# Expert tiles of the second layer: down products three tiles behind the gate products

### Which function is being tuned?

```python
def _L1_ffn_ref(hidden_states, router_w, e_bias, gate_up_proj, down_proj, ...):
    TOP_K = 4
    E, I = (16, 192)
    x = hidden_states.reshape(-1, orig_shape[-1])          # 2048 x 512
    ...
    combine = jnp.zeros((T, E), x.dtype).at[jnp.arange(T)[:, None], topk_idx].add(topk_w)
    def step(acc, xs):
        gu_w, d_w, c = xs
        gu = x @ gu_w.T
        g, u = jnp.split(gu, 2, axis=1)
        y = jax.nn.silu(g) * u @ d_w.T
        return (acc + c[:, None] * y, None)
    routed, _ = jax.lax.scan(step, jnp.zeros_like(x), (gate_up_proj, down_proj, combine.T))
    shared = ...
    return (routed + shared).reshape(orig_shape)
```

### Which lines change?

The down products, with the turning of h and the store, follow the gate products by three tiles (LAG = 3) instead of one. h has four buffers, two in each row slot of x. GpSimd's gathers run ROWS + LAG - 1 = 6 tiles ahead of its scatter-adds instead of 3: six gathers are issued first (the fifth and sixth when tiles 0 and 1 have been turned), then gather j+6 stands before scatter-add j. Row buffers (4) and y buffers (2) are as before. After the last gate product three tiles' down products are left.

```diff
-    ROWS, LISTS = 4, 8
+    ROWS, LISTS, LAG = 4, 8, 3
...
-        h = [x[:, ROWS + 7 + i, 0:W] for i in range(2)]
+        h = [x[:, ROWS + 7 + i // 2, i % 2 * W:(i % 2 + 1) * W] for i in range(LAG + 1)]
...
-                for j in range(ROWS):
+                for j in range(ROWS + LAG - 1):
                     gather(j)
                 for j in range(n_tiles):
-                    if j + ROWS < n_tiles and j:
-                        gather(j + ROWS - 1)
+                    if j + ROWS + LAG - 1 < n_tiles:
+                        gather(j + ROWS + LAG - 1)
                     add(j)
-                    if j + ROWS == n_tiles:
-                        gather(n_tiles - 1)
...
-                before, now = None, expert(0)
-                gate(0, now)
-                turn_rows(1)
-                for j in range(1, n_tiles):
-                    before, now = now, expert(j)
-                    turn_h(j - 1)
-                    gate(j, now)
+                experts = {}
+                for j in range(n_tiles + LAG):
+                    if j < n_tiles:
+                        experts[j] = expert(j)
+                    if j >= LAG:
+                        turn_h(j - LAG)
+                    if j < n_tiles:
+                        gate(j, experts[j])
                     if j + 1 < n_tiles:
                         turn_rows(j + 1)
-                    go_down(j - 1, before)
-                turn_h(n_tiles - 1)
-                go_down(n_tiles - 1, now)
+                    if j >= LAG:
+                        go_down(j - LAG, experts.pop(j - LAG))
...
-                copy_xT(0)
-                silus(0)
-                copy_xT(1)
-                for j in range(1, n_tiles):
-                    silus(j)
+                for j in range(n_tiles + LAG):
+                    if j < n_tiles:
+                        silus(j)
                     if j + 1 < n_tiles:
                         copy_xT(j + 1)
-                    store(j - 1)
-                store(n_tiles - 1)
+                    if j >= LAG:
+                        store(j - LAG)
...
-                    if j >= 2:
-                        v.wait_ge(h_turned, j - 1)
-                    nc.vector.tensor_tensor(h[j % 2], silu[j % 2], bank[j % 2][:, W:2 * W], ALU.mult).then_inc(h_ready, 1)
+                    if j > LAG:
+                        v.wait_ge(h_turned, j - LAG)
+                    nc.vector.tensor_tensor(h[j % (LAG + 1)], silu[j % 2], bank[j % 2][:, W:2 * W], ALU.mult).then_inc(h_ready, 1)
...
-                multiply(0)
-                for j in range(1, n_tiles):
-                    copy_hT(j - 1)
-                    multiply(j)
-                copy_hT(n_tiles - 1)
+                for j in range(n_tiles + LAG):
+                    if j >= LAG:
+                        copy_hT(j - LAG)
+                    if j < n_tiles:
+                        multiply(j)
```

More of the change, by code:

```diff
@@ L1691, in turn_h @@
                     for c, (o, w) in enumerate(parts):
-                        last = nc.tensor.transpose(bank[5][0:w, c * P:(c + 1) * P], h[j % 2][:, o:o + w], pg.ident)
+                        last = nc.tensor.transpose(bank[5][0:w, c * P:(c + 1) * P], h[j % (LAG + 1)][:, o:o + w], pg.ident)
                     last.then_inc(h_turned, 1)
```

### Where does the old version spend its time?

The page is one execution under the profiler, slowest core; times in us unless marked ns, Lnnn a source line. Parts: engine busy times, 40 slices in busy tenths (PEclk is TensorE's granted clock), DMA queues, the critical chain, the costliest instruction groups (busy, mean ns, idle before and its releaser), DMA issues. The chain is left out here.

```text
span 1647.7 us, 18950 instructions
## 1 busy us (share of the span) xinstructions
PE 1346.8 (82%) x5735; PEld 808.7 (49%) x5735; DVE 513.0 (31%) x1356; ACT 404.3 (25%) x688; POOL 649.0 (39%) x611
## 2 busy tenths in 40 slices
PE   0147999599999999990699899789659999999996
PEld 0026776254554545540455577556325555555553
DVE  7875773011111111114410466465401111111110
ACT  3632321011111111111534111223013333233331
POOL 4320577333333333324330334036514555445443
PEclk9977999799999999995899899789869999999998
DMA  9106410299999999964430000652175555555543
GB/s 377 69 1 260 153 61 1 74 337 381 362 380 367 370 385 362 387 205 161 167 144 0 13 1 1 275 154 76 39 192 94 92 101 95 92 97 92 98 77 45
DMA packets 91021, 273.29 MB, mean 166 GB/s; under 512 B 26780, under 2 KB 29596, under 8 KB 77360
## 3 DMA queue, kind: packets, MB, share of 16 engines
q1 hardware_dynamic: 60448, 217.90, 35.2%
q0 software_dynamic: 30496, 54.43, 17.7%
HBM read 223.91 MB, written 52.64 MB: 168 GB/s over the span
## 5 line engine op out<-in xcount | busy, mean ns | idle before, releaser
L1682 PE MATMUL bank<-e_gate_up,x_res 128*128 x632 | 221.3, 494 | 0.8 <-ACT x_res L1728 0.8
L1643 POOL DMA_INDIRECT out<-x_res,e_entries x79 | 124.4, 1574 | 215.3 <-ACT x_res L1740 146.1
L1411 POOL DMA_INDIRECT total<-e_y,e_targets x64 | 91.8, 1435 | 193.8 <-ACT e_y L1507 184.0
L1702 PE MATMUL bank<-e_down,x_res 96*128 x316 | 152.5, 606 | 14.5 <-DMA e_down<-in_down 13.9
L1456 PE MATMUL bank<-e_gate_up,e_xT 128*64 128x352 f32 x1024 | 159.4, 464 | 0.7 <-ACT e_xT L1498 0.7
L499 PE MATMUL bank<-r_xnT,s_gate_up 128*128 128x256 f32 (+2 forms) x640 | 150.8, 395 | 7.3 <-DVE x_res L531 7.3
L1682 PEld LDWEIGHTS bank<-e_gate_up,x_res 128*128 128x128 f32 x632 | 116.0, 194 | 65.9 <-issue 4.7
L499 PEld LDWEIGHTS bank<-r_xnT,s_gate_up 128*128 128x128 f32 (+2 forms) x640 | 114.9, 183 | 39.1 <-issue 12.0
L508 PE MATMUL bank<-s_down,s_hT 128*128 128x512 f32 (+2 forms) x256 | 122.1, 618 | 10.2 <-DVE s_hT L526 10.2
L624 POOL DMA_INDIRECT list<-r_entries,r_slots x96 | 94.9, 988 | 87.9 <-DVE r_entries L847 59.8
L1456 PEld LDWEIGHTS bank<-e_gate_up,e_xT 128*64 128x64 f32 x1024 | 79.8, 138 | 82.8 <-issue 56.9
(11 more groups left out here) (274 smaller groups left out, 1853.5 us busy)
## 6 DMA issues: line engine op xcount, KB each, us to landing
e_gate_up<-in_gate_up SPq DMA_DIRECT2D x64, 1408.0 KB, 9.3
e_down<-in_down SPq DMA_DIRECT2D x32, 1024.0 KB, 12.5
e_down_rest<-in_down_rest SPq DMA_DIRECT2D x32, 384.0 KB, 14.0
e_gate_up<-in_gate_up SPq DMA_DIRECT2D x16, 768.0 KB, 16.3
total<-xa_zeros SPq DMA_DIRECT2D x32, 256.0 KB, 8.8
rows<-r_normed SPq DMA_DIRECT2D x32, 256.0 KB, 3.0
e_down<-in_down SPq DMA_DIRECT2D x16, 384.0 KB, 14.0
x_res<-in_x SPq DMA_DIRECT2D x4, 1024.0 KB, 9.0
```

The source lines that it names most:

```text
L1411: nc.gpsimd.indirect_dma_start(out=dram[f"total0_{e}"], out_offset=bass.IndirectOffsetOnAxis(ap=targets[i][:, e:e + 1], axis=0), in_=y[i][ ...
L1643: nc.gpsimd.indirect_dma_start(out=total, out_offset=bass.IndirectOffsetOnAxis(ap=entries[:, j, 0:1], axis=0), in_=y[j % 2], in_offset=Non ...
L1682: last = nc.tensor.matmul(bank[j % 2][:, 0:2 * W], xT[j % 2][:, k, :], gate_up[:, bass.ds(e * (KC * 2 * W) + k * 2 * W, 2 * W)], start=(k ...
L1702: last = nc.tensor.matmul(bank[6 + j % 2][:], hT[0:w, c, :], down[:, bass.ds(e * (NP * D) + c * D, D)], start=(c == 0), stop=(c == NP - 1))
```

### How fast was the old version?

| what | value |
|---|---|
| time before, median of 3 runs | 1654.49 us (1652.21 to 1656.41) |
| profiled execution, its time | 1649.46 us |
| profiled execution, its span | 1647.7 us |
| TensorE busy over the span | 1346.8 us (82%) |
| GpSimd busy over the span | 649.0 us (39%) |
| TensorE gate products of these tiles (L1682) | 221.3 us |
| TensorE down products of these tiles (L1702) | 152.5 us |
| GpSimd scatter-adds of these tiles (L1643) | 124.4 us busy, 215.3 us idle before them |
| GpSimd gathers of these tiles (L1629) | 82.6 us busy, 26.2 us idle before them |

### What was expected?

The prediction took late-arriving rows to hold up TensorE in the second layer's expert tiles. It summed -24 - 4 + 5 = -23 us, with 1 or 2 back: 1654.5 - 22 = 1632 us, range 1623 to 1642.

### What happened to the run time?

Change in run time: -1.7%.

The kernel with the change took 1628.06 us (median of 4 runs, 1621.62 to 1632.2), the kernel before beside it 1655.45 us (4 runs, 1652.21 to 1657.54): a ratio of 0.9831, 95% interval 0.9806 to 0.9857. The profiled execution of after took 1632.2 us.

A forecast was written before the change was run, and what follows sets the result against it.

The forecast's parts named there:

- late rows: Second layer's expert tiles: rows reach TensorE late, so 73 steps take 386.3 us instead of 362.1; 24 us lost.
- the loop of scatter, gather and turning: GpSimd gathers tile m+4 only after scatter-add of tile m; TensorE turns those rows the moment they land, without slack.
- held scatters: First scatter of every expert waits for earlier ones to land, comes 1 to 2 us late and holds TensorE up.
- the last gather: Rows of the last gate product are gathered last; about 6 of the 24 us are lost before that product.
- leftover waits: Waits expected to remain after the change, taking back 1 or 2 us of the predicted gain.
- the start: Up to the sixth gate product: gate products three and four move into the wait for down weights; 4 us gained.
- the end: Three down products are left, paced by two y buffers and the scatters' landings; about 5 us more than before.
- The rival: Stores wait for scatters through two y buffers, ScalarE delays TensorE, 18 us stay: about 1660 us; chance of slower 0.04.
- the three terms: Steps between sixth and last gate product -24 us, start -4, end +5; sum -23 us.

### Why was the prediction right?

The main cause of the gain is that each gather of rows is issued one step of TensorE earlier before its use. With this alone, the down products left one tile behind, the kernel took 1628.74 us against 1660.43 us before (ratio 0.9817), as fast as the whole change (0.9831); with the three-tile lag of the down products alone it took 1658.17 us (0.9983, interval 0.9955 to 1.001).

- That TensorE needs 4.96 us for a tile and lost the rest to late rows: borne out. From the sixth to the last gate product it took 386.05 us before (the prediction's 386.3 mixed the starts of two views that lie 0.2 us apart) and 361.98 after, which is 73 steps of 4.96 us. Before, 28 of these steps were longer than 5.0 us; after, none was.
- That the loop of scatter, gather and turning had no slack: borne out. Before, a gather landed 4.0 us after its issue and TensorE turned the rows 4.2 us after it; after the change they land after 4.1 us and are turned after 9.1 us (medians). One reading on the way was wrong: the prediction took the gather issued at 1404.66 to land just when TensorE turned its rows, at 1409.16. It landed after 3.7 us, 0.8 us earlier, and TensorE did not wait for it.
- That the late steps come from held scatters, that is, from scatters that wait until those of earlier experts have landed: right for about half of the loss. The prediction put 18 of the 24 us on them and 6 on the last gather. Of the 28 late steps before (longer than 5.0 us), one is that of the last gather (6.0 us). Twelve stand behind a scatter that left over 0.3 us later than the usual 0.82 us after its store; together they are 11.8 us over 4.96 us each. The other 15, 6.2 us in all, stand behind scatters that left within 0.3 us of the usual time, and there the gather itself landed only after 4.1 to 5.1 us. One of these in the kernel before (start us, us, engine, line, operation [idle before <-releaser]):

```profile
1261.63 1.58 POOL L1643 DMA_INDIRECT out<-x_res,e_entries  x1 [2.04 <-ACT x_res L1740]
...
1263.52 1.05 POOL L1629 DMA_INDIRECT x_res<-rows,e_entries  x1 [0.31 <-issue]
...
1268.67 0.66 PE L1670 MATMUL bank<-const,x_res 128*128 128x128 f32 x4 [0.73 <-DMA x_res<-rows,e_entries]
```

The scatter waited only for ScalarE's store, and the rows still came 5.1 us after the gather's issue. With the lag alone both kinds are there too: 13 late steps behind held scatters (16.3 us) and 25 behind the others (10.5 us). In one of the 13, a scatter's landing let the next scatter go 1.2 us late, and TensorE turned the rows behind it 1.4 us late. One step more of lead covers both kinds, and the sum of the prediction did not need the split, as it was taken from the length of the 73 steps. The shares are read from the traces; no run took the scatters' waits away.

- That held scatters come only 1 to 2 us late and their effect would vanish: the effect vanished fully, though the size was a little low. Scatters after the change come up to 2.4 us late (a gap of 7.32 us between two scatters where a step is 4.96), within the 5 us of slack. The 1 or 2 us that the prediction kept for leftover waits were not there.
- That the start gains 4 us and the end loses 5: measured 4.75 and 5.14. These two are all that the lag did here, and they nearly cancel. Without it the first down product waits 16.6 us for weights at the start, which then takes 46.17 us instead of 39.16; with it the down products of four tiles instead of two follow the last gate product, and the end takes 22.83 us instead of 16.66.
- The rival, that two y buffers pass the scatters' waits on to TensorE: not seen. ScalarE's store waits for a scatter twice, 4.7 us in all, both after the last gate product, where the prediction had counted them in the longer end.
- The time: 1632 us was forecast and 1628.06 measured. The sum of the three terms, -23, is -23.7 in the traces. The medians differ by 27.4 us, with an interval of about 24 to 32; what makes up the few us beyond the stage is not settled. The time at which the stage begins differed by up to 9 us between the profiled executions (1197.22 to 1206.43), over the same code.

### What carries over to other kernels?

Where a prefetch is issued by an engine that also waits in order for results, count the time from the prefetch's issue, behind that wait, to its use, and compare it with the measured landing, the late ones too: here 4.2 us of time against 4.0 us of landing (median) passed on late issues and late landings alike, and one step more hid them all. Before a pipeline is deepened in several ways at once, ask which of them gives the lead; here moving the gathers alone did all, with two buffers of h and a lag of one tile. A deeper lag pays at the end what it gains at the start: here 5.1 and 4.8 us.

### What did the runs show of the hardware?

- An indirect gather of up to 128 rows (256 KB) took 4.0 to 4.3 us from issue to landing (medians of the five profiled kernels) and an accumulating scatter of the same size 4.7 to 4.8. The Trainium skill, "DMA: Bandwidth & Descriptors", section "Anatomy of one DMA — SWDGE (gpsimd) path", has a fit of 2.0 us plus bytes / 436e3 per DMA; an estimate from that page for 256 KB would be 2.6 us. The measurement decides for these indirect ones.
- The loop without slack passes small changes of the landing on. With the lag alone and with the last gather alone moved, both with the short lead, gathers landed after 4.2 and 4.3 us (median) instead of 4.0, and 38 and 39 of 73 steps were longer than 5.0 us, against 28 in the profiled execution of before. The kernel with the lead alone, on the same chip as those two and with 4.3 us, had none.
- Before the change TensorE waited 3.5 us for the last rows. The granted clock of the stretch 1612 to 1622 us was 1.00, that of 1626.2 to 1629.7 us, right behind the wait, 0.50, which is the lower of its two levels (1.2 GHz). The last gate products took 3.71 us in the timeline instead of 2.75: the last step took 6.0 us more than 4.96, so the wait cost more than itself.
- In the first layer, where the code is the same, the median landing of the scatters was 4.9 us in the profile of before and 7.3 in that of after (5.4 to 6.5 in the others). The cause is open.
